# Reordering the work inside a slot of grouped-query attention on VectorE and ScalarE

## The diff under test

Nothing is added or taken away; the order of calls inside a slot changes. On VectorE a slot ran the maximum first, then copies, reciprocal, scaling, lower parts of inputs and weights, bias, rotation and splits. Now output copies, bias, rotation and splits come first, then the maximum, then reciprocal, scaling and the lower parts of inputs and weights. On ScalarE the copy of the sums moves from behind the exponential (and the copies of maxima and upper inputs) to in front of it.

```diff
--- before.py
+++ after.py
@@ -1611,25 +1611,13 @@
                     for hh in range(HPG):
                         n = HPG * i + hh
                         for c in range(NC1):
-                            h, k, s, g = head_at(i, p, hh, HEADS_M)
-                            if real(h, NHEAD):
-                                reduce_maxima(h, k % 2, c)
                             h, k, s, g = head_at(i, p, hh, HEADS_Q - 1)
                             if hh == PJ_HH + 1 and c == 0 and real(h, NHEAD):
                                 lower_q(h, k, 1)
                             h, k, s, g = head_at(i, p, hh, -1)
                             pair = HPG // 2 * i + (hh - 1) // 2
-                            if real(h, NHEAD):
-                                if c == SLOT_COPY[1]:
-                                    copy_outputs(h, pair, k, 1)
-                                if c == SLOT_RECIP:
-                                    reciprocals(h)
-                                if c == SLOT_SCALE:
-                                    scale(h, pair, k)
-                            if hh == PJ_HH - 1 and isinstance(i, int) and i == 0 and c - 2 in SLOT_X:
-                                lower_x(SLOT_X.index(c - 2))
-                            if hh == PJ_HH - 1 and c == SLOT_W[1] and real(i + 1, G1):
-                                lower_w(i + 1)
+                            if real(h, NHEAD) and c == SLOT_COPY[1]:
+                                copy_outputs(h, pair, k, 1)
                             if c == SLOT_COPY[0] and real(n, NHEAD):
                                 copy_outputs(n, HPG // 2 * i + hh // 2, hh, 0)
                             if hh == PJ_HH and real(i + 1, G1):
@@ -1644,6 +1632,19 @@
                             for b in range(2):
                                 if c == SLOT_Q[hh][b] + 1 and real(h, NHEAD):
                                     lower_q(h, k, b)
+                            h, k, s, g = head_at(i, p, hh, HEADS_M)
+                            if real(h, NHEAD):
+                                reduce_maxima(h, k % 2, c)
+                            h, k, s, g = head_at(i, p, hh, -1)
+                            pair = HPG // 2 * i + (hh - 1) // 2
+                            if real(h, NHEAD) and c == SLOT_RECIP:
+                                reciprocals(h)
+                            if real(h, NHEAD) and c == SLOT_SCALE:
+                                scale(h, pair, k)
+                            if hh == PJ_HH - 1 and isinstance(i, int) and i == 0 and c - 2 in SLOT_X:
+                                lower_x(SLOT_X.index(c - 2))
+                            if hh == PJ_HH - 1 and c == SLOT_W[1] and real(i + 1, G1):
+                                lower_w(i + 1)
                 out_link, ln_link, sel = Link(dve, link_o), Link(dve, n_link), Link(dve, r_link)
 
                 def out_tile(t):
@@ -1808,6 +1809,11 @@
                     for hh in range(HPG):
                         n = HPG * i + hh
                         for c in range(NC1):
+                            h, k, s, g = head_at(i, p, hh, -1)
+                            if c == SLOT_COPY[1] and real(h, NHEAD):
+                                copy_sums(h, k, 1)
+                            if c == SLOT_COPY[0] and real(n, NHEAD):
+                                copy_sums(n, hh, 0)
                             if real(n, NHEAD):
                                 exps(n, c)
                             if hh == PJ_HH - 1 and isinstance(i, int) and i == 0 and c in SLOT_X:
@@ -1817,11 +1823,6 @@
                             h, k, s, g = head_at(i, p, hh, HEADS_MT)
                             if c == SLOT_MT and real(h, NHEAD):
                                 copy_maxima(h, k % 2)
-                            h, k, s, g = head_at(i, p, hh, -1)
-                            if c == SLOT_COPY[1] and real(h, NHEAD):
-                                copy_sums(h, k, 1)
-                            if c == SLOT_COPY[0] and real(n, NHEAD):
-                                copy_sums(n, hh, 0)
                             if hh == PJ_HH and c in SLOT_K and real(i + 1, G1):
                                 upper_k(i + 1, 1 - p, SLOT_K.index(c))
                             h, k, s, g = head_at(i, p, hh, HEADS_Q)
```

## The program it belongs to

```python
# x: hidden states after layer 0, normalised; positions S = 1024 as in the input
q = (x @ Wq.T + bq)   # 32 heads of 64
k = (x @ Wk.T + bk)   # 8 heads of 64
v = (x @ Wv.T + bv)
q, k = apply_rope(q), apply_rope(k)
scores = einsum('bkgsd,bktd->bkgst', qg, k) * SCALE * key_weights
scores = where(causal, scores, -inf)
a = softmax(scores, axis=-1)
o = einsum('bkgst,bktd->bkgsd', a, v)
out = o @ Wo.T + bo
...
g = silu(_L1_ffn_ref(...))
x = x + s * g
```

## Where the time went without the edit

| | |
|---|---|
| median of 3 runs | 1404.46 us (1400.45 to 1404.55) |
| profiled execution | 1405.7 us, span 1404.0 us |
| TensorE busy (PE) | 1323.0 us, 94% |
| VectorE busy (DVE) | 956.3 us, 68% |
| ScalarE busy (ACT) | 721.3 us, 51% |
| GpSimd busy (POOL) | 511.1 us, 36% |
| chain that ended last | PE 34%, DVE 4%, issue 3%, ACT 1% |

### Its profile

The page is one execution under the profiler, slowest core; times in us unless marked ns, Lnnn a source line. Parts: engine busy times, 40 slices in busy tenths (PEclk is TensorE's granted clock), DMA queues, the critical chain, the costliest instruction groups (busy, mean ns, idle before and its releaser), DMA issues. The chain is left out here.

```text
span 1404.0 us, 25205 instructions
## 1 busy us (share of the span) xinstructions
PE 1323.0 (94%) x6627; PEld 1026.4 (73%) x6627; DVE 956.3 (68%) x2587; ACT 721.3 (51%) x1947; POOL 511.1 (36%) x1114
## 2 busy tenths in 40 slices
PE   4899999799999999989989999999999999999999
PEld 4678888699999999968756666665656566666577
DVE  4575555588888888852566878686777768686411
ACT  2233333388888888870035554645464555546410
POOL 2151311477777777730111223232313222231130
PEclk9999999999999999999989999999999999999999
DMA  6644340100110101001000010101010010101100
GB/s 200 154 114 123 91 128 0 46 24 18 34 30 20 34 17 34 0 1 48 4 11 8 16 33 10 41 9 35 16 33 16 9 34 16 33 16 39 54 27 19
DMA packets 48787, 55.93 MB, mean 40 GB/s; under 512 B 17736, under 2 KB 43424, under 8 KB 48704
## 3 DMA queue, kind: packets, MB, share of 16 engines
q1 hardware_dynamic: 48704, 55.04, 13.9%
HBM read 53.45 MB, written 1.31 MB: 39 GB/s over the span
## 5 line engine op out<-in xcount | busy, mean ns | idle before, releaser
L1772 ACT ACTIVATE PT<-PS 128x512 f32<-128x512 f32 (+3 forms) x384 | 185.6, 490 | 231.8 <-PE PS L1275 228.6
L1308 PE MATMUL PS<-PT,V 128*65 128x512 f32 (+3 forms) x768 | 290.7, 487 | 8.8 <-ACT ROWS L1782 6.2
L1915 POOL TENSOR_SCALAR_AFFINE_SELECT PT<-PT 128x128 f32<-128x128 f32 x256 | 88.3, 352 | 356.3 <-ACT PT L1772 355.2
L1535 DVE CUSTOM_DVE_ANT_0 PS<-PS,MASKW 128x128 f32<-128x128 f32 (+3 forms) x256 | 126.1, 496 | 89.9 <-PE PS L1289 68.3
L1273 PE MATMUL PS<-QH,KHL 128*128 128x512 f32 (+3 forms) x384 | 182.7, 476 | 0.0
L1308 PEld LDWEIGHTS PS<-PT,V 128*65 128x65 f32 x768 | 98.2, 137 | 96.7 <-issue 46.8
L1289 PE MATMUL PS<-KHL,QH 128*128 128x512 f32 (+3 forms) x384 | 139.1, 364 | 7.8 <-DVE MN L1535 5.0
L1275 PE MATMUL PS<-QL,KEYS 65*128 65x512 f32 (+3 forms) x384 | 133.7, 349 | 0.0
L1903 POOL TENSOR_TENSOR TMP<-RAW,T 128x160 f32<-128x160 f32 x128 | 68.0, 553 | 151.3 <-DVE RAW L1551 95.8
L750 PE MATMUL PS<-WRH,XH 128*128 128x384 f32 x256 | 114.3, 446 | 5.1 <-DVE WRL L833 2.9
L1539 DVE TENSOR_REDUCE MN<-PS 128x1 f32<-128x512 f32 x128 | 87.5, 684 | 31.7 <-PE PS L1289 31.7
(11 more groups left out here) (251 smaller groups left out, 3334.4 us busy)
## 6 DMA issues: line engine op xcount, KB each, us to landing
WR<-in_w SPq DMA_DIRECT2D x24, 384.0 KB, 3.3
ROWS<-reciprocals SPq DMA_DIRECT2D x32, 256.0 KB, 3.5
BIG<-routing_weights SPq DMA_DIRECT2D x16, 384.0 KB, 5.3
BR<-in_b SPq DMA_DIRECT2D x24, 192.0 KB, 3.2
BIG<-routing_weights SPq DMA_DIRECT2D x16, 256.0 KB, 4.8
BIG<-in_gate_t SPq DMA_DIRECT2D x8, 384.0 KB, 5.8
BIG<-in_up_t SPq DMA_DIRECT2D x8, 384.0 KB, 6.4
BIG<-in_down_t SPq DMA_DIRECT2D x8, 384.0 KB, 6.8
```

The lines of the kernel that those rows point to most:

```text
L1308: ins = nc.tensor.matmul(PS[0:HD1 + 1, B_O, first - half * 512:512], V1[:, p, j, :], PT[:, at:at + w], start=(j == 0), stop=end)
L1535: v.tensor_tensor_reduce(out=bank, in0=bank, in1=MASKW[:, 512 - w:512], scale=-1.0, scalar=-FAR, op0=ALU.add, op1=ALU.min, accum_out=dst). ...
L1772: nc.scalar.activation(PT[:, at:at + w], PS[:, B_ST + c % 3, 0:w], ACT.Exp).then_inc(expd, 1)
L1915: g_.affine_select(out=x, in_=x, pattern=[[1, P]], compare_op=ALU.is_ge, fill=zero, base=0, channel_multiplier=-1).then_inc(kept, 1)
```

## Expected

TensorE was taken to bound the kernel while attention 1 runs, so only shifts of its waits count. Terms: -2.8 - 1.2 + 6.0 = +2.0 us, giving 1406 us, expected between 1399 and 1412.

## Timing with the edit

Slower: a run takes 0.52% more time than it did.

| | before | after |
|---|---|---|
| median | 1403.82 us (6 runs) | 1411.64 us (1409.07 to 1414.84, 6 runs) |
| profiled execution | 1405.7 us, span 1404.0 us | 1410.97 us, span 1409.3 us |
| ratio | | 1.0052, 95% interval 1.0041 to 1.0063 |

A forecast was written before the change was run, and what follows sets the result against it.

The forecast's parts named there:

- the likeliest case: Whole kernel: 1406 us, within 0.3% of before, chance 0.53; faster had 0.18, slower 0.29.
- its loss: Ordinary heads: second query split waits for ScalarE's upper copies, holds up maxima and scaling, transpose waits; +6.0 us.
- The chain of VectorE in an ordinary head: From upper copies' end at 899.07 through split, maximum 10, scaling, maximum 11 and minimum to 902.58.
- The delay of the transpose: Transpose of the maxima waits 0.25 us for its input in each of 24 heads outside projecting slots, +6.0 us.
- The key split ahead of the last maximum: TensorE's waits for the second key split, 0.9 us at most, shrink; about 0.35 kept each, -2.8 us over eight groups.
- The sum copies on ScalarE: Two sum copies a head go ahead of an exponential and can return part of 2.8 us; taken as -1.2.

## Afterwards

### Why the prediction had the direction and not the size

The forecast was 1406 us with a range of 1399 to 1412, no change as the likeliest case. Measured were 1411.64 us against 1403.82 us, slower by 0.52%: inside the range, at its upper edge, and not the likeliest case. That it lies inside is partly luck: two of the forecast's terms came out too small, one had the wrong sign, and three effects that it had no term for pull both ways.

The main cause is the one that the forecast named for its loss, and it is larger than forecast. In the 24 heads outside the projecting ones VectorE now makes the second query split ahead of maximum 10. The split waits for ScalarE's copies of the upper part; VectorE takes its instructions in order, so maximum 10, the scaling, maximum 11 and the minimum wait too, and TensorE, also in order, stands at the transpose of the maxima in slot 0 of the next head. With the two query splits of these heads alone put back behind the maxima, the changed kernel took 1400.86 us instead of 1411.64, and a group of four heads 75.94 us instead of 77.13. VectorE's waits between 800 and 1300 us (total, times, longest) show the block, here before the change:

```profile
DVE QL L1588 <- ACT QH L1804: 4.3, 14, 0.4
```

and here after it:

```profile
DVE QL L1588 <- ACT QH L1805: 47.4, 46, 1.8
```

With the splits put back these waits come to 4.7 us. VectorE was busy for 68% of the span before and after and had this time to spare. What cost was which instructions stood behind the wait. The page "Trainium Architecture — The Big Picture" of the Trainium skill (section "Inside one NeuronCore") says that each engine has its own instruction stream and that engines meet only at semaphores. The traces agree: 46 splits waited 47.4 us for ScalarE, with a maximum behind them.

Step by step:

- *The chain of VectorE in an ordinary head* (upper copies' end, split, maximum 10, scaling, maximum 11, minimum) was forecast as 3.51 us and measured 3.49 us (897.01 to 900.50 us in the head read after the change). Right.
- *The delay of the transpose*, forecast as 0.25 us in each of 24 heads, 6.0 us in all, was too small. It is 0.28 us in the kind of head that the forecast had read, but 0.34 and 0.48 us in the two other kinds (distance from the maxima matmul to the transpose, 0.34, 0.40 and 0.54 us against 0.06 us unhindered). That is 1.10 us a group where the forecast had 0.75 us, and putting the splits back returned 1.19 us a group, 8.0 us over the six whole groups of the trace and the last heads. The step that failed is that one head stood for three kinds.
- *The key split ahead of the last maximum* was forecast to keep 0.35 us a group, 2.8 us over eight groups. This step failed by the most: the projecting head did not get shorter but 0.67 us longer, 28.55 us against 27.88. The wait of 0.87 us for the key split went, but TensorE now waits 1.47 us for maximum 7, which ends up behind a copy, a bias and a rotation and was no term of the sum, and 0.40 us for the minimum. Putting maxima 7 and 8 of this head first took the wait of 1.47 us away and returned 0.40 us a group, 2.8 us over the seven projecting heads of the trace: the projecting head took 27.95 us and the next one 0.21 us more, with waits of 0.46 us for the key split, 0.32 us for the minimum and 0.55 us for a reduction. So nothing of the forecast gain was kept there either.
- *The sum copies on ScalarE* were forecast as -1.2 us; with them alone, the kernel before went to 1399.91 us, a ratio of 0.9971, about -4 us. The forecast read the middle of the stage, and 2.8 us of the gain lie behind the last transpose, where the last two heads had four waits of 0.6 to 0.9 us for the sums.
- *The output copies* were no term of the sum. Ahead of maximum 1 they gain 0.58 us a group: with this copy put back the group took 77.71 instead of 77.13 us, though the kernel's time stayed at 1411.42 us.

In one group the parts come to 1.19 + 0.40 - 0.58 - 0.22 = +0.79 us (splits, maxima 7 and 8, output copy, sum copies), of a measured +1.00 us (76.13 to 77.13); 0.2 us are not assigned. Undoing the two costs together gave 75.55 us, the sum of the single trials.

The groups do not make up the whole 7.8 us between the medians. The loop over groups has two jumps, at each of which TensorE waits for VectorE, and in the profile of the changed kernel the granted clock fell behind both. The heads there took 3.4 and 4.7 us over a head of the same kind elsewhere; before the change, without a fall, it was 1.2 and 1.3 us. The profiled executions, with spans of 1404.0 and 1409.3 us, add up so:

| stretch | after minus before |
|---|---|
| six whole groups, without what the heads at the jumps have over their kind | +5.8 us |
| what the heads at the jumps have over their kind | +5.5 us |
| behind the last transpose | -2.8 us |
| first three heads (granted clock 0.92 before, 0.97 after) | -1.7 us |
| ahead of the first transpose, and the last heads | -1.5 us |

Groups and end alone make +3.0 us: there the gains pay for much of what the splits and maximum 7 cost, and a good part of the slowdown is likely the clock at the jumps. The same holds for the 10.8 us that putting the splits back returned: 8.0 us are in the heads as such, and the heads at the jumps took 4.4 us less, without a fall. What makes the clock fall stays open. TensorE stands there twice, and with the second of these waits removed the changed kernel took 1409.32 us, the same ratio to before (1.0051 against 1.0052). No trial took the falls away alone, and each kernel has one profile, so the share of the clock in the 7.8 us is argued and not shown.

### What to carry to other kernels

Before an instruction is moved ahead in an in-order queue, look at the semaphore that it waits for and at everything behind it that another engine needs: a split that waits 1.4 us for ScalarE is free at the end of a slot and costs in front of a reduction. Where heads, tiles or slots come in kinds, read the slack in each kind. A long wait in the table is no price: undoing a wait of 1.47 us returned 0.40 us, while 1.19 us came from waits of the matmuls that the table put at 0.5 us a group, so the distance between two events that recur on the engine that bounds the stage is the better measure. It leaves out what comes once or twice, here 5.5 us at the jumps and 2.8 us at the end, so the stretches have to be added up to the span as well.

### What the runs showed of the hardware

A delay of TensorE can be missing from the idle time of its matmuls. In the head shown after the change the transpose came 0.28 us later than unhindered, and the timeline prints no wait before it: the matmul ahead of it is printed as running until 900.44, and the remaining 0.12 us are not listed. The load of its weights shows the delay: it prints a wait of 0.38 us for the minimum. The Trainium skill's page "Perfetto Trace Analysis" (section "Summary: the profiler window per engine type") calls TensorE's reported end an estimate. The trace fits this: before the change the transpose started at 902.33, 0.16 us ahead of the printed end of that matmul:

```profile
902.27 0.22 PE L1289 MATMUL PS<-KHL,QH 128*128 128x128 f32 x1
```

At the jump of the loop VectorE stands for 2.77 to 3.01 us in all eight profiles with nothing to wait for that the profile shows. TensorE then waits for its maxima, and after the change the granted clock fell behind this. The timeline after the change:

```profile
980.48 0.30 DVE L1535 CUSTOM_DVE_ANT_0 PS<-PS,MASKW 128x128 f32<-128x128 f32 x1 [2.84 <-issue]
...
980.89 0.44 PE L1289 MATMUL PS<-KHL,QH 128*128 128x384 f32 x1 [1.53 <-DVE MN L1535]
...
982.05 0.80 PE L1289 MATMUL PS<-KHL,QH 128*128 128x512 f32 x1 [0.55 <-DVE MN L1535]
...
983.57 1.42 PE L1273 MATMUL PS<-QH,KHL 128*128 128x512 f32 x1
```

and the stretches of 4 us at both jumps after the change (busy time of PE, PEld, DVE, ACT and POOL, then granted clock, DMA share and GB/s):

```profile
976.00:980.00 4.00, 3.25 (x16) 2.00 (x14) 1.60 (x3) 1.94 (x5) 2.93 (x6) 1.00 0.02 6
980.00:984.00 4.00, 2.56 (x7) 1.51 (x7) 2.76 (x9) 0.55 (x2) 0.86 (x3) 0.68 0.03 4
984.00:988.00 4.00, 4.00 (x18) 2.79 (x17) 1.34 (x5) 1.63 (x3) 0.00 (x0) 0.89 0.03 3
1136.00:1140.00 4.00, 2.36 (x12) 1.97 (x11) 1.92 (x7) 2.10 (x6) 1.32 (x5) 0.81 0.04 6
1140.00:1144.00 4.00, 4.00 (x9) 1.95 (x8) 1.28 (x7) 0.60 (x1) 0.18 (x1) 0.50 0.00 0
```

The clock is at 2.4 GHz in the first of these stretches, at 1.2 GHz for a part of the next three and for all of the last one, and a matmul that takes about 0.8 us in the same slot elsewhere took 1.42 us. Before the change the same stretches were at 1.00. In the eight profiles the clock fell at neither jump in three kernels (the one before, and the changed one with the query splits put back behind the maxima, or with the output copy put back behind maximum 1). It fell at one jump in two (the kernel before with only the sum copies moved, and the changed one with maximum 1 first in the first head behind the jump), and at both in three (the changed kernel, the one with maxima 7 and 8 of the projecting head first, and the one with these and the splits put back). A head at the jump took 1.2 to 1.9 us more than its kind elsewhere without a fall and 3.0 to 4.7 us with one. With the splits put back, TensorE waited 1.32 and 0.55 us at a jump and the clock stayed; with only the sum copies moved it waited 1.46 us once and the clock fell. So the length of the wait alone does not tell.
